# Moving the sums of the gate and up weights from GpSimd to VectorE, one unit in each of steps 1 to 24

## What was changed

Each of steps 1 to 24 handles one unit. The five sums stand in VectorE's program, after the copy of the transposed attention weights (`aT_evac`) and before the query copy. GpSimd still issues the loads; that of the next unit now stands behind the roots and the first bias row of a step. The store's place in SP's queue moves ahead of the even row's load, and the first eight transposing loads of the next stage move from rows 44 to 51 to rows 50 to 52.

```diff
-FIRST_UNIT, UNITS_IN = 2, 20
+FIRST_UNIT = 1
...
-def units_made(step):
-
-    if not FIRST_UNIT <= step < UNITS_IN:
-        return ()
-    n = UNITS_IN - FIRST_UNIT
-    return range((step - FIRST_UNIT) * NUNIT // n, (step - FIRST_UNIT + 1) * NUNIT // n)
+def unit_made(step):
+
+    return step - FIRST_UNIT if 0 <= step - FIRST_UNIT < NUNIT else None
...
@@ GpSimd
             for i in range(NSTEP - 5):
                 if i % 4 == 1 and i // 4 + 2 < NQ:
                     x_quad(i // 4 + 2)
-                for k, u in enumerate(units_made(i)):
-                    if k == 0 and u + 1 < NUNIT:
-                        unit_load(u + 1)
+                u = unit_made(i)
                 if i >= 2:
                     for r in (2 * (i - 2), 2 * (i - 2) + 1):
                         root(r)
                     add_bias(2 * i - 2)
-                for k, u in enumerate(units_made(i)):
-                    if k and u + 1 < NUNIT:
-                        unit_load(u + 1)
-                    unit_sums(u)
+                if u is not None and u + 1 < NUNIT:
+                    unit_load(u + 1)
                 if i >= 2:
                     add_bias(2 * i - 1)
...
@@ SyncE
             for r in range(NRT):
+                if r % 2 == 0 and unit_made(r // 2) is not None:
+                    unit_store(unit_made(r // 2))
                 xr_load(r)
-                if r % 2 == 0:
-                    for u in units_made(r // 2):
-                        unit_store(u)
-                if 44 <= r < 52:
-                    if r == 44:
-                        for k in range(2):
-                            q.wait_ge(s_y1bst[k], 16 * 4)
-                            q.wait_ge(s_wst[k], 16 * NP)
-                    y_piece(0, r - 44)
+                if r == 50:
+                    for k in range(2):
+                        q.wait_ge(s_y1bst[k], 16 * 4)
+                        q.wait_ge(s_wst[k], 16 * NP)
+                for k in {50: (0, 1, 2, 3), 51: (4, 5), 52: (6, 7)}.get(r, ()):
+                    y_piece(0, k)
...
@@ VectorE
+            def unit_sums(u):
+
+                m = make[u % 2]
+                w22, w11, w12, w21 = m[:, 0], m[:, 4], m[:, 7], m[:, 8]
+                v.wait_ge(s_wq[u % 2], 32 * (u // 2 + 1))
+                v.tensor_tensor(m[:, 1], w11, w12, ALU.add).then_inc(s_wsp, 1)
+                v.tensor_tensor(m[:, 2], w11, w22, ALU.add).then_inc(s_wsp, 1)
+                v.tensor_tensor(m[:, 3], w21, w22, ALU.add).then_inc(s_wsp, 1)
+                v.tensor_tensor(m[:, 5], w21, w11, ALU.subtract).then_inc(s_wsp, 1)
+                v.tensor_tensor(m[:, 6], w12, w22, ALU.subtract).then_inc(s_wsp, 1)
...
             for i in range(NSTEP):
                 if 1 <= i <= NGW:
                     aT_evac(i - 1)
+                if unit_made(i) is not None:
+                    unit_sums(unit_made(i))
                 j = qk_tile(i)
                 if j is not None:
                     qk_evac(j, 0)
```

More of the change, by code:

```diff
@@ L301, in unit_load @@
                 g.dma_start(make[u % 2][:, 7:9], wgu_h.ap()[u, :, 2:4]).then_inc(s_wq[u % 2], 16)
[L303 to L312, removed]
             def y_sum(b, m, rows):
```

## The computation

```python
def attn(x, W_qkv, b_qkv, W_out, b_out):        # x: 16 x 4096 x 1024, 16 heads of 64
    qkv = (x @ W_qkv + b_qkv).reshape(B, L, 3, 16, 64)
    q, k, v = qkv.transpose(2, 0, 3, 1, 4)
    # windows of 256 rows, one every 128 rows; the 64 x 64 scores are over the head's dimensions
    a = softmax(einsum('bhndw,bhnew->bhnde', qw, kw) * 64 ** -0.5)
    o = einsum('bhnde,bhnew->bhndw', a, vw)     # windows put one after the other, cut to L rows
    return o @ W_out + b_out

def ffn(x, w_gate, w_up, w_down):               # int32 weights, 3072 x 1024, times 1/127
    return (silu(x @ wg.T) * (x @ wu.T)) @ wd.T

x = layernorm(x + attn(x, ...))
x = layernorm(x + ffn(x, ...))
```

## Where the time went without the edit

| | |
|---|---|
| time, median of 3 runs (lowest, highest) | 2549.74 us (2542.17, 2881.42) |
| profiled execution: its time; span of the slowest core | 2516.45 us; 2514.9 us |
| busy share PE, DVE, ACT, POOL | 97%, 64%, 32%, 43% |
| L308 to L312, the five sums on POOL | 24 of each, 1153 to 1155 ns each |
| PE L649 (query/key) waiting for DVE L940 (residual), 100 to 700 us | 35.7 us, 6 times, longest 8.6 |
| DVE L940 waiting for POOL L337 (bias row), up to 850 us | 84.7 us, 14 times |
| POOL L300 (unit load) waiting for the store of `w_made` | 117.6 us, 22 times |
| start of L649 in two undisturbed steps in a row (chain of waits) | 111.58 and 130.93 us |
| first and last of the 31 score maxima, L916, in 80 to 720 us | 87.1 and 709.2 us |

### One profiled run, no edit

The page is one execution under the profiler, slowest core; times in us unless marked ns, Lnnn a source line. Parts: engine busy times, 40 slices in busy tenths (PEclk is TensorE's granted clock), DMA queues, the critical chain, the costliest instruction groups (busy, mean ns, idle before and its releaser), DMA issues.

```text
span 2514.9 us, 42137 instructions; the slowest of 8 cores (2490.0 to 2514.9 us)
## 1 busy us (share of the span) xinstructions
PE 2432.5 (97%) x13952; PEld 1120.4 (45%) x13952; DVE 1599.2 (64%) x2088; ACT 812.9 (32%) x1006; POOL 1092.5 (43%) x983
## 2 busy tenths in 40 slices
PE   7998998899989999999999999999999999999998
PEld 3444444344534444444444444444444444444443
DVE  1454455455556766666666666676667677777775
ACT  1243343244454333333333333333332212121212
POOL 0376667554462423443242333324554434343433
PEclk9998989899999999999999999999999999999999
DMA  9588787867477699876766767686776555555552
GB/s 204 129 204 217 209 215 194 197 191 172 138 242 228 206 210 208 233 223 195 225 206 208 219 199 225 197 219 209 212 231 209 193 207 203 202 208 202 202 203 107
DMA packets 300868, 509.25 MB, mean 202 GB/s; under 512 B 79472, under 2 KB 163440, under 8 KB 294896
## 3 DMA queue, kind: packets, MB, share of 16 engines
q10 hardware_dynamic: 117312, 262.17, 31.4%
q1 hardware_dynamic: 163840, 210.30, 28.9%
q0 software_dynamic: 19504, 34.08, 9.4%
HBM read 367.56 MB, written 156.24 MB: 208 GB/s over the span
## 4 chain that ended last, share of the span: by engine, by line
PE 78%; DMA 9%; POOL 8%; issue 2%; DVE 2%; ACT 1%; POOLq 0%; ACTq 0%; DVEq 0%; SPq 0%
PE unit L729 45%; PE unit L833 23%; DMA w_scr<-w_made 5%; PE unit L649 4%; PE unit L719 4%; DMA x_fm<-xq 2%; PE unit L662 2%; POOL xr L337 1%; POOL w_made L312 1%; POOL w_made L310 1%; POOL w_made L311 1%; POOL w_made L308 1%; POOL w_made L309 1%; DMA wb<-w_scr 1%; DMA wa<-w_scr 1%
## 5 line engine op out<-in xcount | busy, mean ns | idle before, releaser
L440 POOL TENSOR_TENSOR ca<-ca,cb 128x1024 f32<-128x1024 f32 x96 | 225.0, 2344 | 706.8 <-ACT cb L1211 706.8
L729 PE MATMUL unit<-y_sum,wb 128*128 128x512 bf16 x2304 | 516.9, 381 | 3.9 <-ACT cb L1211 2.1
L833 PE MATMUL unit<-wd,hsum 128*128 128x512 bf16 x1920 | 428.4, 381 | 2.8 <-ACT da L1253 2.8
L729 PE MATMUL unit<-y_sum,wa 128*128 128x512 bf16 x1536 | 366.0, 381 | 2.0 <-DMA wa<-w_scr 1.7
L729 PE MATMUL unit<-yraw,wa 128*128 128x512 bf16 x1536 | 365.9, 381 | 0.0
L729 PEld LDWEIGHTS unit<-y_sum,wb 128*128 128x128 bf16 x2304 | 226.1, 98 | 279.3 <-issue 17.8
L833 PEld LDWEIGHTS unit<-wd,hsum 128*128 128x128 bf16 x1920 | 188.6, 98 | 232.1 <-issue 11.1
L1009 DVE TENSOR_TENSOR cc<-unit,ca 128x1024 f32<-128x1024 f32 x96 | 117.6, 1225 | 268.8 <-POOL ca L440 268.8
L649 PE MATMUL unit<-wqkv_bf,x_fm 128*128 128x512 bf16 x960 | 232.6, 403 | 35.7 <-DVE y L940 35.7
L719 PE MATMUL unit<-wout_bf,attn_out 128*128 128x512 bf16 x1024 | 234.4, 388 | 7.1 <-ACT attn_out L1121 6.6
L729 PEld LDWEIGHTS unit<-y_sum,wa 128*128 128x128 bf16 x1536 | 150.8, 98 | 186.1 <-issue 13.1
(11 more groups left out here) (92 smaller groups left out, 2939.2 us busy)
## 6 DMA issues: line engine op xcount, KB each, us to landing
wa<-w_scr ACTq DMA_DIRECT2D x96, 1024.0 KB, 6.7
wb<-w_scr ACTq DMA_DIRECT2D x96, 768.0 KB, 4.6
h_scr<-hs SPq DMA_DIRECT2D x96, 512.0 KB, 3.6
ht<-h_scr SPq DMA_DIRECT2D x32, 1536.0 KB, 7.0
xr<-x SPq DMA_DIRECT2D x64, 512.0 KB, 6.2
y_scr<-y ACTq DMA_DIRECT2D x64, 512.0 KB, 4.2
yres<-y_scr SPq DMA_DIRECT2D x32, 1024.0 KB, 4.9
out<-yout ACTq DMA_DIRECT2D x64, 512.0 KB, 2.6
```

Of the source, the lines that this page charges most:

```text
L440: g.tensor_tensor(ca[:, i % 2, :], ca[:, i % 2, :], cb[:, :], ALU.subtract).then_inc(s_t, 1)
L729: mm = t.matmul(bank[:, 512 * gu:512 * (gu + 1)], w[:, 128 * dc:128 * (dc + 1)], y_of(m, i // NP % 2)[:, dc, :], start=begin and dc == 0, ...
L833: mm = t.matmul(half(bank, r), a, wdown[m][:, c, :], start=begin and c == 0, stop=c == 11, skip_group_check=True)
```

## On the chip

New time over old: 1.039, so slower.

The changed kernel takes 2668.73 us (median of 4 runs, 2639.27 to 2789.57), against 2545.95 us for the kernel before; the ratio is 1.039, 95% interval 1.0208 to 1.0572. (The medians are over all runs, the ratios over those that were not disturbed, so the two do not divide exactly.) Runs of both on another chip were closer together: 2611.4 against 2529.15 us, ratio 1.0327 (1.0307 to 1.0347). The profiled execution took 2639.27 us, its slowest core, core 6, 2637.7 us.

The account below looks back on a forecast made before the run. TensorE, when fed, was taken to bound the first 700 us. Recovered losses of -61 us, late-load waits of +132 and lower clock of +25 gave +96 us, a forecast of 2645 us, range 2590 to 2705.

Parts of the forecast that it names:

- Some 61 us of the kernel before are lost in steps with two units on GpSimd: Attention stage: about 61 us lost, 35.7 of them TensorE waiting for a residual, the rest mostly clock; the change recovers them.
- the 28 steps taken at 19.35 us: First to last score maximum, 622.1 us: 28 undisturbed steps and two shorter ones of about 9 us make 561.
- Each of 22 steps then waits for a load asked for too late: Steps 3 to 24: VectorE waits for blocks ahead of the query copy; about 6 us a step, 132 us.
- The blocks land the median 6.7 us after the second issue: Load of the next unit: second issue from about 358.5, blocks there at 365.2; shortest landing 4.7 us.
- The estimate of 2.1 us for five sums: VectorE's queue ahead of the query copy: five sums, by the 0.42 us of a copy as large, end at 367.3.
- The lower clock adds an estimated 25 us on top: TensorE in the attention stage: each wait is likely to lower the clock, an estimated 25 us.
- Were the blocks there in time, the kernel would take 2490 us: Strongest way to not slower: sums fit VectorE's 3.03 us idle time ahead of the query copy; faster by over 2%, 0.06.
- The sum of +96 us: Whole kernel: -61 + 132 + 25 us; slower by over 2% given a chance of 0.83.
- a load asked for 2.4 us earlier makes a step 2.4 us shorter: GpSimd's load ahead of one bias row: 22 steps each 2.4 us shorter plus clock, kernel 2580 to 2615 us.

## Review

### Why the prediction was right, and where its terms were off

The main cause: GpSimd asks for a unit's blocks only behind both roots and a bias row of a step, and VectorE, which runs its queue in order, wants them right behind the copy of the transposed weights, with the query copy behind it. VectorE waited 210.5 us for blocks in the profiled execution, 8.8 us a unit, and TensorE 85.0 us for the query copy, which frees the PSUM bank it needs. With the sums moved down behind the softmax and nothing else changed, the kernel took 2469.1 us where the changed one took 2611.4 on the same chip. With the load moved to the front of GpSimd's step, and the sums left where the change put them, it took 2479.0 us, a ratio of 0.982 to the kernel before. So neither VectorE's work nor the load as such costs the time: with the early load the attention stage took 592.4 us on average over the cores, 19 more than the 573.4 with the sums on GpSimd and one unit a step, where the changed kernel, on another chip, took 724.4. The order of the two costs the rest.

The prediction said 2645 us, 2590 to 2705, slower; 2668.73 was measured, and 2611.4 on another chip. Point by point:

- *Some 61 us of the kernel before are lost in steps with two units on GpSimd, and the change gives them back.* Right in mechanism. With one unit a step and the sums left on GpSimd the kernel took 2470.1 us against 2524.6, 54.5 us less, and the wait of the query product for the residual, 35.7 us, was gone. The whole gain was to be had by the schedule alone. The count was a little off: of the 28 steps taken at 19.35 us the first takes only 13.4 even undisturbed, so on the core that was read 66.6 us were lost; on average over the cores it was 55.1.
- *Each of 22 steps then waits for a load asked for too late, about 6 us at full clock, 132 us in all.* Right in mechanism, and somewhat large. In 18 middle steps of each of the eight cores (the changed kernel on that other chip) the copy of the transposed weights started 13.47 us before the end of the key copy on average, where it is 8.11 in the undisturbed steps with one unit a step and the sums on GpSimd (cores 0, 1, 2 and 7): 5.4 us a step, 118 in 22 steps.
- *The blocks land the median 6.7 us after the second issue.* Too long: 5.6 us on the slowest core. The figure came from a kernel whose steps are shorter and whose transfer engines were busier (share 0.77 in a window of 100 us where the changed kernel has 0.55). The estimate of 2.1 us for five sums was also a little high, as they start 0.34 us apart: 1.8 us.
- *The lower clock adds an estimated 25 us on top.* The clock did fall: the first projection behind a stop ran at 0.50, the lower of the two levels, 1.2 GHz, and the residual then waited for it (1.81 us in one step of core 6). The part of a step behind the key copy, in which it lies, took 12.81 us where it is 11.24 in those undisturbed steps: 1.6 us a step, 35 in 22 steps, if all of it is put down to the clock. With the clock kept at 0.95 to 0.97 (core 1, 200 to 500 us) by matrix products put into the stop, this part took 11.99 us, 0.8 less, or 18 in 22 steps. The 25 us lie between the two; the prediction did not work them out from anything, so that is luck. And the filling hardly shortened the step, 26.06 us against 26.28: the blocks landed a median 5.8 to 6.2 us after the issue and not 5.1 to 5.4, and the ratio was 1.0309 (1.0281 to 1.0336) against 1.0327 (1.0307 to 1.0347), no gain that is shown. Whether the filling itself delays the load stays open.
- *A term that was left out.* In the first profiled execution the clock stayed low behind the last unit as well, where no step stops: 0.81 in each 20 us from 720 to 840 us on core 6, between the two levels. On cores 2 to 7 a step took 23.3 us there and not 19.3 or 19.4, and on average over the cores the last seven steps took 137.4 us against 119.5 on the other chip. What held the clock down there stays open.
- *Were the blocks there in time, the kernel would take 2490 us.* 2479.0 with an early load. The path was the right one; the condition for it was not met.

The sum of +96 us came out near the growth of the stage, 95.9 us between the kernel before (628.5) and the changed kernel on the other chip (724.4), because the errors of its terms partly cancel: the stop was taken 14 us too large, the rest of the slower step 10 too small, and the gain some 6 too large. So the direction and the cause were foreseen, and part of the closeness is luck.

What the prediction implied, that a load asked for 2.4 us earlier makes a step 2.4 us shorter, is not so. With the load moved ahead of one bias row the kernel gained nothing (ratio 1.0335, 1.0307 to 1.0362), since the load then took 7.0 to 7.4 us to land where it had taken 5.1 to 5.4. The likely reason is that it met the rows and stores that the residuals of the same step release: the transfer engines' share was 1.15 when it was issued, and 0.38 at the later time. This is read from the shares of one step of each kernel; no run took those transfers away. The Trainium skill says in "DMA: Bandwidth & Descriptors", section "Issuing engines are not separate DMA queues", that transfers started by the scalar, sync and gpsimd engines run on the same 16 engines and interleave; the landing times agree with that.

### What to carry to other kernels

When work moves to another engine, its wait moves too: look at who issues the data and what that engine must get through first, and at what stands behind the wait in the new queue. A wait with nothing urgent behind it cost little here: with the sums behind the softmax VectorE waited 91.8 us, and the kernel took 2469.1 us, its stage 588.2 against the 573.4 with the sums left on GpSimd. With the wait ahead of a copy that frees a PSUM bank the kernel took 142.3 us more. Before work is moved off a busy engine, try spreading it evenly where it is: that alone brought about as much (ratio 0.979) as the best of the moved versions (0.977). And when a stop closes a loop through several engines, what is gained at one place of it can be lost at another: two edits that shortened one part of the step (products in TensorE's stop, and the load ahead of one bias row), by 0.8 and by 1.9 us, lengthened the load's landing and left the time where it was.

### What the runs showed of the hardware

A sum of two 128x512 bf16 tiles in SBUF takes VectorE 0.42 us alone, but 2.56 to 2.58 us when it meets GpSimd's f32 addition of 128x1024, itself 2.36 us: the difference of about 2.15 us is nearly one GpSimd instruction, and it comes twice in a row. In the kernel with the early load the medians of the fourth and fifth sum were 2.57 and 2.56 us (core 1), where in the changed kernel all five took 0.42 in the step shown. The Trainium skill, "SBUF — State Buffer", section "Who interferes with whom", says that a VectorE instruction with two inputs in SBUF contends with a GpSimd instruction that reads SBUF, and calls the port pair that the two engines share an exclusive lock. These rows agree.

The clock was granted at 0.50, 1.2 GHz, right behind a stop of TensorE of 4.26 us, and was back at 1.00, 2.4 GHz, from 356 us on. The changed kernel, core 6, around that stop, which ended at 349.7:

```profile
350.00:352.00 2.00, 1.55 (x31) 1.06 (x28) 1.90 (x3) 0.00 (x0) 0.00 (x0) 0.50 0.04 8
352.00:354.00 2.00, 2.00 (x6) 0.76 (x5) 0.97 (x3) 1.83 (x3) 0.00 (x0) 0.50 0.00 0
354.00:356.00 2.00, 2.00 (x8) 0.79 (x7) 0.69 (x1) 1.91 (x2) 0.00 (x0) 0.76 0.11 42
356.00:358.00 2.00, 2.00 (x11) 0.88 (x9) 1.22 (x1) 0.14 (x1) 0.00 (x0) 1.00 0.72 284
```

In 2 us at 0.50 there are 6 products, where there are 11 at 1.00. "TensorE: Matmul & The Clock Gate" of the Trainium skill describes the same pattern in the section "HAM oscillation — how this bites in real kernels": work that stops for data again and again starts at the lower clock each time.
